# Self attentions: key blocks of four heads made by one VectorE operation from PSUM, scores in two rounds of 32x32 tiles around the value products

### Which function is being tuned?

```python
# sa, 16 heads of 8 channels
q, k, v = (split_heads(x @ W + b) for W, b in ((Wq, bq), (Wk, bk), (Wv, bv)))
scores = jnp.einsum('bhqd,bhkd->bhqk', q, k) / math.sqrt(hd)
scores = jnp.where(causal[None, None], scores, -10000.0)
ctx = jnp.einsum('bhqk,bhkd->bhqd', jax.nn.softmax(scores, axis=-1), v)
out = ctx.transpose(0, 2, 1, 3).reshape(b, s, d) @ Wo + bo
# wa: the same with scores + pos_bias, and
attn_out = flat * jax.nn.sigmoid(xn @ gate_w + gate_b) @ out_w + out_b
```

### Which lines change?

The copy of k from PSUM is gone. One VectorE operation reads the k product in PSUM, adds the bias and multiplies with a mask of 4 heads (128 x 512 out). GpSimd makes no key blocks. Row blocks of 32 channels now hold 4 heads each, so the scores are 16 matmuls of 32 rows x 32 columns, 128 wide, in two rounds of 8. The value product, which had a stage of its own ahead of the scores, stands between the two rounds. In wa the gate's tanh becomes a stage of its own that waits for the key blocks.

```diff
-        UPDATE=42, V_PRODUCT=17, VALUE=23, BIAS=36, INNER=23),
+        UPDATE=42, GATE=17, VALUE=23, BIAS=36, INNER=23),
...
-        V_PRODUCT=14, VALUE=19, BIAS=26, INNER=13),
+        GATE=14, VALUE=19, BIAS=26, INNER=13),
...
-    k_t = mem.sbuf("k_t", [P, 2, BG, S])
-    k_blocks = [mem.sbuf(f"k_blocks{i}", [P, BG, H // 2, S]) for i in range(2)]
+    k_blocks = [mem.sbuf(f"k_blocks{i}", [P, HG, BG * S]) for i in range(2)]
...
-    def key_block(engine, parity, b):
-        return engine.tensor_tensor(
-            k_blocks[parity][:, b, :, :],
-            k_t[:, parity, b, :].rearrange("p (o k) -> p o k", o=1).broadcast_to([P, HALF_HEADS, S]),
-            const["head_in_half"].rearrange("p (h o) -> p h o", o=1).broadcast_to([P, HALF_HEADS, S]), ALU.mult)
 
...
-        g = step.group(BLOCK)
-        if g:
-
-            pool.wait_ge(k_copied, first + g.n + 1)
-            if g.n >= 2:
-                pool.wait_ge(scored, first + g.n - 1)
-            for b in range(KEY_BLOCKS_ON_POOL):
-                last = key_block(nc.gpsimd, g.parity, b)
-            last.then_inc(pool_blocks, 1)
...
-                pe.wait_ge(gate_done if windowed else q_copied, g.n)
+                pe.wait_ge(k_spread, first + g.n)
+                if windowed:
+                    pe.wait_ge(gate_done, g.n)
...
-        g = step.group(V_PRODUCT)
-        if g:
-
-            if g.n >= 1:
-                pe.wait_ge(v_blocked, first + g.n)
-            else:
-                bank_freed(pe, "v")
-            for b in range(BG):
-                mm = nc.tensor.matmul(v_bank[:, b * D:(b + 1) * D],
-                                      xn_t[g.parity][:, b, :, :].rearrange("p r k -> p (r k)"), w_v,
-                                      start=True, stop=True)
-            mm.then_inc(v_product, 1)
         g = step.group(SCORE)
         if g:
 
             pe.wait_ge(q_copied, first + g.n + 1)
-            pe.wait_ge(pool_blocks, first + g.n + 1)
-            pe.wait_ge(dve_blocks, first + g.n + 1)
+            pe.wait_ge(k_spread, first + g.n + 1)
             if g.n >= 1:
                 pe.wait_ge(bounded, first + g.n)
+                pe.wait_ge(v_blocked, first + g.n)
             else:
                 bank_freed(pe, "score")
-            for half in range(2):
-                dims = slice(half * HALF_ROWS, (half + 1) * HALF_ROWS)
+                bank_freed(pe, "v")
+            for part in range(2):
+                for half in range(2):
+                    i = 2 * half + part
+                    dims = slice(i * GROUP_DIMS, (i + 1) * GROUP_DIMS)
+                    for b in range(BG):
+                        mm = nc.tensor.matmul(score_banks[b * S:(b + 1) * S, half, part * P:(part + 1) * P].rearrange(
+                                                  "p (h k) -> p h k", h=HG),
+                                              q_t[dims, g.parity, b, :],
+                                              k_blocks[g.parity][dims, :, b * S:(b + 1) * S],
+                                              start=True, stop=True)
+                if part == 1:
+                    mm.then_inc(scored, 1)
+                    continue
+                mm.then_inc(half_scored, 1)
+
                 for b in range(BG):
-                    mm = nc.tensor.matmul(score_banks[b * S:(b + 1) * S, half, 0:HALF_HEADS * S],
-                                          q_t[dims, g.parity, b, :],
-                                          k_blocks[g.parity][dims, b, :, :].rearrange("p h k -> p (h k)"),
+                    mm = nc.tensor.matmul(v_bank[:, b * D:(b + 1) * D],
+                                          xn_t[g.parity][:, b, :, :].rearrange("p r k -> p (r k)"), w_v,
                                           start=True, stop=True)
-            mm.then_inc(scored, 1)
+                mm.then_inc(v_product, 1)
+
+                pe.wait_ge(half_scored, first + g.n + 1)
...
-                act.wait_ge(dve_blocks, first + g.n - 1)
-                act.wait_ge(pool_blocks, first + g.n - 1)
-            nc.scalar.activation(k_t[:, g.parity, :, :].rearrange("p b k -> p (b k)"), qk_bank[:, 2 * P:3 * P],
-                                 ACT.Identity, bias=b_k).then_inc(k_copied, 1)
-            if g.n >= 2:
                 act.wait_ge(scored, first + g.n - 1)
             nc.scalar.activation(q_t[:, g.parity, :, :].rearrange("p b k -> p (b k)"), qk_bank[:, P:2 * P],
                                  ACT.Identity, bias=scaled[:, 0:1], scale=QK_SCALE).then_inc(q_copied, 1)
-            if windowed:
-                nc.scalar.activation(gate[:, g.n, :], qk_bank[:, 3 * P:4 * P], ACT.Tanh,
-                                     bias=scaled[:, 1:2], scale=0.5).then_inc(gate_done, 1)
+        g = step.group(GATE)
+        if g and windowed:
+
+            act.wait_ge(k_spread, first + g.n + 1)
+            nc.scalar.activation(gate[:, g.n, :], qk_bank[:, 3 * P:4 * P], ACT.Tanh,
+                                 bias=scaled[:, 1:2], scale=0.5).then_inc(gate_done, 1)
...
-            dve.wait_ge(k_copied, first + g.n + 1)
+            dve.wait_ge(q_copied, first + g.n + 1)
             if g.n >= 2:
                 dve.wait_ge(scored, first + g.n - 1)
-            for b in range(KEY_BLOCKS_ON_POOL, BG):
-                last = key_block(nc.vector, g.parity, b)
-            last.then_inc(dve_blocks, 1)
+            nc.vector.scalar_tensor_tensor(
+                out=k_blocks[g.parity][:, :, :],
+                in0=qk_bank[:, 2 * P:3 * P].rearrange("p (o k) -> p o k", o=1).broadcast_to([P, HG, P]), scalar=b_k,
+                in1=const["head_in_group"].rearrange("p (h o) -> p h o", o=1).broadcast_to([P, HG, P]),
+                op0=ALU.add, op1=ALU.mult).then_inc(k_spread, 1)
```

More of the change, by code:

```diff
@@ L93, in shape_constants @@
         "query_of_row": row % S == np.arange(S)[None, :],
-        "head_in_half": (row // DH) % (H // 2) == np.arange(H // 2)[None, :],
         "head_in_group": (row // DH) % HG == np.arange(HG)[None, :],
@@ L661 @@
 ATTENTION_SIGNALS = """
-    prepared xn_done xn_turned xn_copied qk_product q_copied k_copied pool_blocks dve_blocks v_product
+    prepared xn_done xn_turned xn_copied qk_product q_copied k_spread half_scored v_product
     v_blocked scored bounded maxed shift_done exped p_turned p_copied pv_done inverted z_normed z_turned
@@ L686, in attention_buffers @@
     scaled = [mem.sbuf(f"scaled{i}", [P, 3]) for i in range(2)]
-    return (xn, xn_t, q_t, k_t, k_blocks, v_blocks, shifted, maxima, probs, probs_t, inv_den, z_rows, z_t, x_bias, scaled)
+    return (xn, xn_t, q_t, k_blocks, v_blocks, shifted, maxima, probs, probs_t, inv_den, z_rows, z_t, x_bias, scaled)
 def self_attention(nc, mem, shared, banks, timing, norm, next_norm, bank_freed, buffers, signals, windowed, inner=None):
     (RSTD, NORMED, TURN, COPY, PRODUCT, SPLIT, BLOCK, SCORE, BOUND, MAXIMUM, SHIFT, EXP, TURN_P, COPY_P, SUM,
-     NORM_Z, TURN_Z, COPY_Z, GATE_Z, OUT, UPDATE, V_PRODUCT, VALUE, BIAS, INNER) = TICKS["wa" if windowed else "sa"].values()
-    HALF_HEADS, HALF_ROWS = H // 2, P // 2
+     NORM_Z, TURN_Z, COPY_Z, GATE_Z, OUT, UPDATE, GATE, VALUE, BIAS, INNER) = TICKS["wa" if windowed else "sa"].values()
+    HALF_HEADS = H // 2
     VW = ATTENTION_COLS
-    KEY_BLOCKS_ON_POOL = 2
     x, const, weight, column, row = (shared[k] for k in ("x", "const", "weight", "column", "row"))
@@ L712, in self_attention @@
         w_o, bias = weight("sa_o"), row("sa_bo")
-    (xn, xn_t, q_t, k_t, k_blocks, v_blocks, shifted, maxima, probs, probs_t, inv_den, z_rows, z_t, x_bias, scaled) = buffers
+    (xn, xn_t, q_t, k_blocks, v_blocks, shifted, maxima, probs, probs_t, inv_den, z_rows, z_t, x_bias, scaled) = buffers
     scaled = scaled[windowed]
@@ L724, in self_attention @@
     z_of = z_bank[:, 0:NHG * VW].rearrange("p (g c) -> p g c", g=NHG)
-    (prepared, xn_done, xn_turned, xn_copied, qk_product, q_copied, k_copied, pool_blocks, dve_blocks, v_product,
-     v_blocked, scored, bounded, maxed, shift_done, exped, p_turned, p_copied, pv_done, inverted, z_normed, z_turned,
+    (prepared, xn_done, xn_turned, xn_copied, qk_product, q_copied, k_spread, half_scored,
+     v_product, v_blocked, scored, bounded, maxed, shift_done, exped, p_turned, p_copied, pv_done, inverted, z_normed, z_turned,
      z_copied, o_product, x_biased, x_updated, gate_done, gated, y_done) = signals
@@ L1040, in self_attention @@
     done = first + GROUPS
-    ends = {"qk": (gate_done, GROUPS) if windowed else (q_copied, done), "v": (v_blocked, done),
+    ends = {"qk": (gate_done, GROUPS) if windowed else (k_spread, done), "v": (v_blocked, done),
             "score": (bounded, done), "pt": (p_copied, done), "z": (z_normed, done), "zt": (z_copied, done),
```

### What did one profiled run look like?

One profiled execution on the slowest core, in us unless ns is written; L12 is line 12 of the kernel. 1 busy time (PEld: TensorE's weight loads), 2 busy tenths in 40 slices (PEclk: granted clock), 3 DMA queues, 4 the chain that ended last, 5 costly groups with the idle time before them and its releaser, 6 DMA issues.

```text
span 185.8 us, 4853 instructions; the slowest of 8 cores (178.6 to 185.8 us)
## 1 busy us (share of the span) xinstructions
PE 149.0 (80%) x1608; PEld 112.6 (61%) x1608; DVE 140.0 (75%) x543; ACT 112.3 (60%) x346; POOL 67.8 (37%) x104
## 2 busy tenths in 40 slices
PE   0408999999999997758766987899977588889992
PEld 0205577767767764545553765577755377769992
DVE  1049667888798896066879799999999968579894
ACT  1204497988989986615676435556587586485440
POOL 1227606638540400332445232225886544420000
PEclk9999999999999999687999699999999969999998
DMA  4899999992000000000000000000000000000001
GB/s 109 229 242 180 238 356 326 234 337 95 5 2 5 0 0 4 2 0 4 2 4 0 0 5 0 0 5 0 4 0 4 0 4 2 2 0 4 0 28 30
DMA packets 5080, 11.43 MB, mean 61 GB/s; under 512 B 576, under 2 KB 3264, under 8 KB 4928
## 3 DMA queue, kind: packets, MB, share of 16 engines
q1 hardware_dynamic: 4192, 10.33, 19.9%
q10 hardware_dynamic: 864, 0.79, 1.7%
HBM read 10.86 MB, written 0.26 MB: 60 GB/s over the span
## 4 chain that ended last, share of the span: by engine, by line
PE 52%; DVE 26%; issue 7%; ACT 6%; DMA 5%; POOL 3%; SPq 1%; DVEq 0%; ACTq 0%; POOLq 0%
PE all_banks L384 8%; PE all_banks L403 6%; PE all_banks L416 6%; DMA all_x<-in_x_dram 5%; PE all_banks L499 5%; PE all_banks L474 5%; PE all_banks L1773 4%; PE all_banks L1787 4%; DVE attention_k_blocks L735 4%; DVE attention_shifted L1003 2%; PE all_banks L1522 2%; PE all_banks L1512 2%; ACT attention_v_blocks L923 2%; PE all_banks L881 1%; ACT gelu_hidden L1539 1%
## 5 line engine op out<-in xcount | busy, mean ns | idle before, releaser
L522 ACT ACTIVATE xa_probs<-xa_masked,xa_neg_max 128x257 f32<-128x257 f32 x64 | 31.7, 499 | 9.5 <-DVE xa_neg_max L538 9.5
L538 DVE CUSTOM_DVE_ANT_0 xa_masked<-all_banks,xa_mask 128x257 f32<-128x257 f32 x64 | 24.0, 421 | 6.6 <-PE all_banks L403 6.5
L511 ACT ACTIVATE xa_probs_t<-all_banks 128x512 f32<-128x512 f32 x32 | 19.1, 597 | 9.8 <-PE all_banks L384 8.3
L384 PE MATMUL all_banks<-all_constants,xa_probs 128*128 128x128 f32 x128 | 20.6, 286 | 2.6 <-ACT xa_probs_t L511 2.6
L384 PEld LDWEIGHTS all_banks<-all_constants,xa_probs 128*128 128x128 f32 x128 | 15.9, 149 | 4.9 <-ACT xa_probs L522 2.4
L403 PE MATMUL all_banks<-xa_k_t,xa_q_blocks 32*128 32x257 f32 x128 | 12.5, 462 | 6.9 <-DVE xa_q_blocks L605 6.9
L416 PE MATMUL all_banks<-all_keys_t,all_matrices 128*128 128x257 f32 x32 | 12.8, 484 | 5.4 <-DMA all_keys_t<-in_ctx_t_dram 5.4
L735 POOL TENSOR_TENSOR attention_k_blocks<-attention_k_t,all_constants 128x256 f32<-128x256 f32 x16 | 11.2, 722 | 14.0 <-ACT attention_k_t L907 14.0
L360 POOL TENSOR_TENSOR xa_own_inv<-xa_inv_den,all_constants 128x512 f32<-128x512 f32 x4 | 4.2, 1047 | 26.2 <-DVE xa_inv_den L566 26.2
L1773 PE MATMUL all_banks<-late_x_t,all_matrices 128*128 128x256 f32 x40 | 11.9, 388 | 0.5 <-ACT moe_gate L1802 0.5
L522 ACT ACTIVATION_READ_ACCUMULATOR xa_probs<-xa_masked,xa_neg_max 128x1 f32 x64 | 12.2, 190 | 0.0
(11 more groups left out here) (239 smaller groups left out, 389.8 us busy)
## 6 DMA issues: line engine op xcount, KB each, us to landing
all_matrices<-in_matrices_dram SPq DMA_DIRECT2D x1, 2756.5 KB, 18.6
all_keys<-in_ctx_rows_dram SPq DMA_DIRECT2D x4, 512.0 KB, 17.8
all_keys_t<-in_ctx_t_dram SPq DMA_DIRECT2D x3, 514.0 KB, 11.7
xa_mask<-in_mask_dram SPq DMA_DIRECT2D x3, 514.0 KB, 14.7
all_keys_t<-in_ctx_t_dram ACTq DMA_DIRECT2D x4, 128.5 KB, 7.5
xa_mask<-in_mask_dram SPq DMA_DIRECT2D x1, 385.5 KB, 10.4
all_rows<-in_rows_dram SPq DMA_DIRECT2D x1, 384.5 KB, 13.3
all_matrices<-in_matrices_dram ACTq DMA_DIRECT2D x2, 128.0 KB, 5.0
```

The source lines that it names most:

```text
L384: mm = nc.tensor.transpose(turned[:, at:at + P], probs[s % 2][:, 2 * part + i, c * P:(c + 1) * P], const["identity"])
L511: nc.scalar.activation(probs_t[s % 2][:, 2 * part:2 * part + 2, :, :].rearrange("p i c k -> p (i c k)"), turned, ACT.Copy).then_inc(p_copi ...
L522: last = nc.scalar.activation(probs[p % 2][:, i, :], masked[p % 2][:, i, :], ACT.Exp, bias=neg_max[:, p, i:i + 1], scale=-1.0, accum_out=d ...
L538: nc.vector.tensor_tensor_reduce(masked[s % 2][:, i, :], scores[i][:, 0:KEYS], mask_add[:, s * KEYS:(s + 1) * KEYS], 1.0, BIG, ALU.add, AL ...
```

### How fast was the old version?

| what | value |
|---|---|
| time, median of 3 runs | 185.91 us |
| the profiled execution's own time | 187.61 us |
| span of its slowest core (the cores: 178.6 to 185.8) | 185.8 us |
| PE busy | 149.0 us (80%) |
| VectorE (DVE) busy | 140.0 us (75%) |
| ScalarE (ACT) busy | 112.3 us (60%) |
| GpSimd (POOL) busy | 67.8 us (37%) |
| 88 to 92 us (sa): PE, DVE, ACT, POOL busy | 2.73, 3.19, 3.25, 1.29 us of 4 |
| 132 to 136 us (wa): the same | 2.94, 3.83, 2.34, 3.62 us of 4 |
| keys copied from PSUM, ACT (L907) | 8 x 382 ns |
| key blocks, POOL and DVE (L735) | 16 x 722 ns and 16 x 671 ns |

### What was expected?

The prediction took the key blocks to stand in the pace-setting chain of both self attentions. 1.5 us less in sa and 2 us in wa, together 3.5 us, gave 182.4 us, range 180.0 to 185.4 us.

### Faster or slower?

Slower: a run takes 4.8% more time than it did.

The kernel after takes 195.53 us, median of 4 runs (193.3 to 196.84); the kernel before, on the same chip, 186.26 us (185.83 to 187.48). The ratio is 1.048, with a 95% interval of 1.041 to 1.056, so the change costs 4.8%.

What follows compares the result with a forecast made beforehand.

Steps and rivals of the forecast that it cites:

- the two VectorE block operations: Key blocks in both self attentions: two operations, 1.33 us, become one of 685 ns from PSUM, saving 0.65 us per group.
- up to 0.5 us off the shift: VectorE's shift, 1.10 us beside GpSimd's key blocks: up to 0.5 us back in some groups if GpSimd stretches it.
- an undisturbed shift: VectorE's shift in a stretch of the wa chain, taken as 0.61 us against 1.10 us during GpSimd's key blocks.
- the two rounds of small tiles: Scores on TensorE: both rounds together cost about what the old scores did, 0.67 us, streamed columns being as many.
- the value product between the rounds: TensorE, each group: 1.16 us product and scores run during shift and exponential; turning reached some 0.6 us after the exponential's end.
- 1.5 us less in sa and 2 us less in wa: Sums: sa about 0.5 us over three periods; wa 3.8 us, counted as 2 for VectorE's order and later values.
- small records that do not overlap and late values: Scores and ScalarE held back: whole gain lost, 0.2 us more in 8 groups, 187.5 us; slower by over 0.5%: 0.07.

### Why was the prediction wrong?

The forecast was 182.4 us, with 180.0 to 185.4 as the range; 195.53 us was measured.

**The main cause.** The change moves the value product of both self attentions from its place ahead of the scores, where it ran while VectorE and GpSimd made key blocks, to between the two rounds of scores. TensorE is then left without work while the key blocks are made (1.3 us in one group of the slowest core, 0.7 us in the next), and in the first attention, called sa, its granted clock stays at 0.50 (1.2 GHz) for 20 us and more on six of eight cores and until 91 or 92 us on the other two. The kernel before stands at 1.00 on every core from 86 to 96 us. At half clock the chain of scores, values, scores, turning and next product takes 6.9 us from the second group to the third instead of 4.7. With that one product put back ahead of the scores, and all else of the change kept, the kernel took 184.37 us, 0.990 of the time before; with that move made alone in the kernel before, which also parts the two halves of its scores, it took 205.31 us, 1.100 of it. And with the product made twice, so that TensorE has work in the wait and waits for the same things as in the change, it took 188.94 us instead of 195.53.

What these runs show is that work in that place brings the clock back, not how long a wait it takes to lose it. The kernel before has waits too, of 0.67 and 0.50 us in one group of sa, and stands at 1.00 with them.

The Trainium skill, "TensorE: Matmul & The Clock Gate", section "HAM oscillation — how this bites in real kernels", describes a matmul kernel in which the wait for each DMA between two bursts of matmuls sends TensorE back to 1.2 GHz. The traces here agree in part: 0.50 with waits of 1.3 and 0.7 us, 1.00 on seven of eight cores with that place filled, but 1.00 also before the change with its waits of 0.67 and 0.50 us.

Step by step:

- *The prediction took the two VectorE block operations, 1.33 us, for one of 0.685 us.* Right in kind: the new one takes 0.75 us, so 0.6 us per group are saved.
- *It took up to 0.5 us off the shift of some groups once GpSimd makes no blocks.* Right, a little large: the shift went from a mean of 850 ns to 683 ns, and from 1.10 us to 0.68 us where it had been longest. The 0.61 us that it took for an undisturbed shift was only the part of one that lay on a chain; the whole operation takes 0.68 us.
- *It took the two rounds of small tiles to cost what the old scores did.* Too low: 1.02 us instead of 0.67 at full clock. With the tiles changed alone the kernel took 187.07 us, 1.010 of the time before.
- *It took the value product between the rounds to give back 0.6 us per group, with TensorE reaching the turning that much after the exponential.* This is the step that failed, twice. First, it was worked out at full clock, and the clock was taken as given although the kernel before falls to half on every core between 70 and 86 us, around the start of sa: at half clock scores and values take 3.2 us, not 1.83. Second, at full clock too it was too small: in the windowed attention, called wa, the four groups take 16.0 us from first to last bound with the product between the rounds, on the two cores whose clock stayed at 1.00 there, and 13.4 us with it ahead, so the move costs 2.5 us over three gaps, 0.85 us each.
- *It summed up to 1.5 us less in sa and 2 us less in wa.* Measured: sa 5.3 to 5.9 us more on six of eight cores, 1.6 to 1.7 us more on the other two; wa 1.5 us more on the two cores whose clock stayed full there and 2.0 to 4.5 us more on the six where it fell. With the product ahead the traces give part of what was meant: sa 1.6 to 2.0 us less on four cores but 0.2 to 0.4 us more on the four whose clock came back late, wa 1.0 us less on all, and 1.4 us less in the mean span of the cores, 180.1 against 181.5.
- *It named small records that do not overlap and late values as the way to the other side, at 187.5 us.* The small records were a part of it, with the 1% that the tiles cost. Late values were the right place but the wrong engine: not ScalarE held back, but TensorE left idle ahead of them.

In wa a second wait shows even on a core at full clock. Core 3 after (start, length, engine, line, instruction, idle before):

```profile
137.37 0.37 ACT L893 ACTIVATE attention_q_t<-all_banks,attention_scaled 128x128 f32<-128x128 f32 x1
...
138.04 0.74 DVE L957 SCALAR_TENSOR_TENSOR attention_k_blocks<-all_banks,all_constants 128x512 f32<-128x512 f32 x1
...
138.81 0.37 ACT L899 ACTIVATE wa_gate<-all_banks,attention_scaled 128x128 f32<-128x128 f32 x1 [0.41 <-DVE attention_k_blocks L957]
...
139.32 0.30 PE L776 MATMUL all_banks<-all_constants,attention_xn 128*128 128x128 f32 x1 [1.55 <-ACT wa_gate L899]
```

The gate's tanh now waits for the key blocks (138.04 + 0.74), and the turning of the next group's rows waits for the gate: TensorE stands idle for 1.55 us, L776's bracket. With the value product ahead of the scores the gate's wait is in the program as well, and the stretch is 13.4 us. What the gate's new place costs by itself was not measured.

How the 9.5 us of the mean span (181.5 to 191.0) divide can be read from the run with the filled wait. It has the chain of the change and nearly no half clock in the two attentions (on one core until 90 us): its mean span is 184.8 us. So at least 191.0 - 184.8 = 6.2 us are the clock's, and at most 184.8 - 181.5 = 3.3 us, the filler's own work among them, are what the longer chain costs beyond the gains of the rest. That is a reading across kernels that differ in the filler as well, not a measurement of either by itself.

### What carries over to other kernels?

Before moving a product in TensorE's order, ask what TensorE will do in the place that it leaves: work that fills a wait for another engine can be worth its place twice, for its overlap and for the clock. Price a chain through TensorE at both clocks wherever the trace shows the granted clock falling nearby; the longer chain here took 14.3 to 14.8 us in sa at full clock, filler included, about what the kernel before took, and 20 us at half. And when a change has parts that do not need each other, time them apart: here the new key blocks with their tiles made the kernel 1% faster, and the moved product cost 11 us.

### What did the runs show of the hardware?

- TensorE was busy 3.7 to 4.9 of each 5 us by the profile's records, and its clock stayed at 0.50 for 20 us all the same; before, with 3.6 to 3.9 of 5 us busy, it stayed at 1.00. The busy share of the records does not tell whether the clock will come back, as the same matmuls count for longer at half clock.
- Nor do unbroken records alone: with the value product ahead, core 0 was 4.40 and 4.87 us busy of 5 between 80 and 90 us and came back only at about 93 us, while core 3 of the same run was back by 84 us. What decides between the two courses is not settled by these runs.
- Matmuls on different rows of the array ran together when they stood together: 4 score matmuls on one half of the rows and 4 on the other took 0.67 us in one round, and 0.64 us for each four with the value product between them (all at full clock).
- VectorE's shift, both operands in SBUF, took 1.10 us in the three of eight that ran while GpSimd made key blocks and 0.68 to 0.78 us in the others (slowest core of the kernel before), and 0.68 us in the kernel after, where GpSimd makes none; VectorE's bound, reading PSUM, took 0.69 us in both kernels.
